# Two copies of gate inputs change their places in a recurrence of two groups

## The edit

On ScalarE the third gate's copy leaves the place behind its own sigmoid; it now stands between the two activations and the high part, one slot later, and is made for the other group. On VectorE the copy for the other two gates leaves the place behind the state product and stands between cell sum and state product of the same group. No operation is added or left out.

```diff
                         nc.scalar.activation(gate[:, g, I_], psGI[g][:, 0, 0:D], ACT.Sigmoid).then_inc(q[g]["i_ready"], 1)
+                        if 0 <= m < r.steps - 1:
+                            fill_o(o, m + 1)
                         if k < r.steps:
                             keep_hi(o, k)
                         act.wait_ge(q[g]["o_made"], n + 1)
                         nc.scalar.activation(gate[:, g, O_], psO[g][:, 0:D], ACT.Sigmoid).then_inc(q[g]["o_ready"], 1)
-                        if i + 1 < r.steps:
-                            fill_o(g, i + 1)
...
                         nc.vector.tensor_tensor(c[:, g], ig[:, g], before, ALU.add).then_inc(q[g]["c_ready"], 1)
+                        if i + 1 < r.steps:
+                            fill_gi(g, i + 1)
                         dve.wait_ge(q[g]["tanh_ready"], n + 1)
                         if r.full(i) and (i > 0 and r.full(i - 1)):
                             dve.wait_ge(q[g]["os_ready"], r.kept(i - 1) + 1)
                         nc.vector.tensor_tensor(h[:, g], gate[:, g, O_], tc[:, g], ALU.mult).then_inc(q[g]["h_ready"], 1)
-                        if i + 1 < r.steps:
-                            fill_gi(g, i + 1)
```

## The program it belongs to

```python
def step(carry, xs):
    h, c = carry
    xi_t, xf_t, xg_t, xo_t = xs
    i_t = jax.nn.sigmoid(xi_t + h @ V_i)
    g_t = jnp.tanh(xg_t + h @ V_c)
    o_t = jax.nn.sigmoid(xo_t + h @ V_o)
    c_new = h * c + i_t * g_t
    h_new = o_t * jnp.tanh(c_new)
    return ((h_new, c_new), h_new)
(_, _), hs = lax.scan(step, (h0, c0), (xi, xf, xg, xo))
```

## Baseline

| what | before |
|---|---|
| time, median of 3 runs | 3912.92 us (3911.91 to 3916.52) |
| the profiled execution's own time | 3905.99 us |
| its span | 3904.2 us |
| granted TensorE clock, share of full speed | 0.977 |
| state products (line 1922), two in a row | start at 3606.30 and 3609.20 us, 2.90 us apart |
| high parts (line 1876), ScalarE | 0.37 us each, ended at 3604.72 us |
| cell sum (line 1918) of 3605.17 us | 0.41 us, ended at 3605.58 us |

### One profiled run, no edit

One profiled execution on the slowest core, in us unless ns is written; L12 is line 12 of the kernel. 1 busy time (PEld: TensorE's weight loads), 2 busy tenths in 40 slices (PEclk: granted clock), 3 DMA queues, 4 the chain that ended last, 5 costly groups with the idle time before them and its releaser, 6 DMA issues. The chain is left out here.

```text
span 3904.2 us, 82334 instructions
## 1 busy us (share of the span) xinstructions
PE 3518.3 (90%) x30903; PEld 2983.8 (76%) x30903; DVE 2901.9 (74%) x4329; ACT 2431.1 (62%) x6248; POOL 1323.2 (34%) x740
## 2 busy tenths in 40 slices
PE   8878888888869979999999979999999978888887
PEld 7755555555559968888888868888888867788886
DVE  4659999999958854777777755777777766777787
ACT  4537888888845545666666645665666632677776
POOL 0009999999935532000000011000000023222254
PEclk9989999999989989999999989999999989999999
DMA  5564111211123332000000021000000046555475
GB/s 150 188 194 111 43 43 38 64 43 43 41 67 120 119 105 76 17 17 17 17 17 12 12 75 44 17 17 17 17 17 12 12 158 207 163 138 135 138 222 167
DMA packets 204759, 303.87 MB, mean 78 GB/s; under 512 B 18464, under 2 KB 156576, under 8 KB 201376
## 3 DMA queue, kind: packets, MB, share of 16 engines
q1 hardware_dynamic: 195232, 291.51, 25.0%
q10 hardware_dynamic: 9216, 8.39, 0.6%
HBM read 199.18 MB, written 100.66 MB: 77 GB/s over the span
## 5 line engine op out<-in xcount | busy, mean ns | idle before, releaser
L729 POOL TENSOR_TENSOR mx_big<-mp_lvs,mx_big 128x1280 f32<-128x1280 f32 (+1 forms) x224 | 710.1, 3243 | 291.0 <-ACT mp_lvs L649 288.7
L704 DVE TENSOR_TENSOR mx_big<-mp_psL,mx_big 128x2816 f32<-128x2816 f32 (+1 forms) x224 | 690.9, 3138 | 20.8 <-PE mp_psO L594 15.7
L656 ACT ACTIVATE mp_cut<-mp_psO,mx_mask 128x128 f32<-128x128 f32 x2048 | 551.2, 404 | 138.7 <-PE mp_psO L594 108.1
L594 PE MATMUL mp_psO<-mx_big,mp_pair 128*16 128x256 f32 x8192 | 498.9, 383 | 107.8 <-DVE mx_big L704 85.4
L1368 PE MATMUL sv_psO<-at_v_hi,sv_p_hi 128*128 128x258 f32 x2048 | 583.5, 285 | 13.4 <-DVE sv_p_lo L1456 10.3
L1368 PE MATMUL sv_psO<-at_v_lo,sv_p_hi 128*128 128x258 f32 x2048 | 578.3, 282 | 0.0
L1368 PE MATMUL sv_psO<-at_v_hi,sv_p_lo 128*128 128x258 f32 x2048 | 578.0, 282 | 0.0
L1387 ACT COPY sv_S<-sv_psS 128x512 f32<-128x512 f32 x512 | 300.5, 587 | 378.4 <-PE sv_psS L1342 278.0
L594 PEld LDWEIGHTS mp_psO<-mx_big,mp_pair 128*16 128x16 f32 x8192 | 326.8, 126 | 244.0 <-DVE mx_big L704 136.6
L1431 DVE TENSOR_TENSOR sv_run<-sv_run,sv_S 128x512 f32<-128x512 f32 x448 | 318.1, 710 | 248.6 <-ACT sv_S L1387 248.1
L1456 DVE TENSOR_TENSOR sv_p_lo<-sv_S,sv_p_hi 128x512 fp32r<-128x512 f32 x512 | 354.1, 692 | 108.3 <-ACT sv_p_hi L1396 107.6
(11 more groups left out here) (265 smaller groups left out, 7834.8 us busy)
## 6 DMA issues: line engine op xcount, KB each, us to landing
re_xg<-xg SPq DMA_DIRECT2D x192, 384.0 KB, 3.3
xg<-ga_xg SPq DMA_DIRECT2D x32, 768.0 KB, 3.9
att<-mx_big SPq DMA_DIRECT2D x16, 1024.0 KB, 6.2
mp_pair<-att SPq DMA_DIRECT2D x128, 128.0 KB, 3.0
mx_big<-rv SPq DMA_DIRECT2D x14, 1024.0 KB, 11.4
fr_xr<-in_x SPq DMA_DIRECT2D x16, 512.0 KB, 4.7
fr_xl<-in_x SPq DMA_DIRECT2D x32, 256.0 KB, 4.1
rv<-fr_rvs SPq DMA_DIRECT2D x16, 512.0 KB, 3.2
```

Of the source, the lines that this page charges most:

```text
L594: mm = pe.matmul(psO[32 * j:32 * j + 2 * H, c % 2, q, :], pair[:, s, :, :, c * YC + y], Z[:, c % 2, y, :], start=True, stop=True, tile_pos ...
L656: ins = nc.scalar.activation(cut[:, s, c, :, h * DK:(h + 1) * DK], psO[:, c % 2, :, h * DK:(h + 1) * DK], ACT.Copy, scale=mask[:, h:h + 1])
L704: nc.vector.tensor_tensor(Z[:, c % 2, 0:m], psL[:, s, 0:D].unsqueeze(1).broadcast_to([P, m, D]), rv_place(big, seventh, b, c)[:, 0:m], ALU ...
L729: nc.gpsimd.tensor_tensor(Z[:, c % 2, m:YC], lvs[:, s, :].unsqueeze(1).broadcast_to([P, YC - m, D]), rv_place(big, seventh, b, c)[:, m:YC] ...
```

## Measured

Change in run time: -0.46%.

The changed kernel takes 3896.39 us, against 3913.22 us for the kernel before on the same chip: ratio 0.9954, 95% interval 0.9943 to 0.9964. It is 17 us faster by these medians and 18 by the ratio; 34 us had been forecast.

What follows compares the result with a forecast made beforehand. No engine is full; one chain of waits through TensorE, ScalarE and VectorE sets the 2.90 us slot. A 0.26 us gain, partly given back, leaves 0.185 us over 191 slots, 35 us rounded to 34: 3879 us, 3865 to 3894.

Steps and rivals of the forecast that it cites:

- First failed step: Whole recurrence: each of 191 slots gets 0.185 us shorter, 35 us in all, rounded down to 34.
- Second failed step: ScalarE ahead of the high part: slot shrinking by x makes it x - 0.11 late, turning 0.26 us into 0.185.
- Tanh of the cell would start as soon as the cell sum is complete: ScalarE, each slot: tanh can start about 0.06 us behind the cell sum, some 0.21 us earlier.
- The low part and the cell sum would move ahead by 0.07 us: VectorE: low part waits only for the high part, starts some 0.07 us earlier, and the cell sum moves too.
- The two-gate copy in VectorE's idle time might hold the state product: VectorE: product held to 3606.48 or so, slot some 0.06 us longer, kernel 3925 us; chance of slower 0.04.
- The clock: Follow-up runs' theory, not in the prediction: granted clock under 1.00 in the recurrence takes the gain; no chance given.

## Review

### Why the forecast had the right sign and twice the size

The forecast was 34 us less from a slot shorter by 0.185 us in all 191 slots; measured were 17 us (ratio 0.9954, 0.9943 to 0.9964). The main cause of the gain is the third-gate copy gone from between the third gate's sigmoid and tanh of the cell: moved alone it gives the whole of it (ratio 0.9951, 0.9934 to 0.9968), while the two-gate copy moved alone gives none (0.9999, 0.9990 to 1.0009). The gain is half as large as forecast because it comes in two passes of three, and there at 0.115 us a slot. Two steps of the forecast failed.

- **First failed step: "Over 191 slots that is 35 us."** The rows came from pass 2 and were applied to all three passes. In pass 3, 64 slots, GpSimd also adds the residual for the output. Its addition takes 0.92 us, VectorE's cell sum starts during it and ends 0.28 us behind it, and so takes 0.62 us instead of 0.41. The slot there was 2.900 us before and is 2.905 us with the change. With that addition cut to 16 columns the changed kernel's cell sum takes 0.41 us, a pass-3 slot 2.785 us, and the time falls by 7.7 us to 3887.97 us; the same cut in the kernel before leaves its slot at 2.900 us.
- **Second failed step: the copy moved on ScalarE gives back only 0.075 of a gain of 0.26 us a slot.** The gain was about right, the place of the loss too; the loss was twice as large. The state's high part, which ScalarE splits off right behind the moved copy, comes 0.15 us later behind the turn (TensorE's transpose of the state) than before: 0.18 us behind its end instead of 0.03. The forecast let the activations ahead of the moved copy follow the other group's turn, so that the delay would be the shortening less 0.11 us. They follow the gate products instead, and these start 0.05 us behind the end of the other group's high part, which the same copy has made late. That closes a ring: high part, gate products, candidate's tanh, sigmoid, moved copy, next high part, 0.44 + 1.49 + 0.28 + 0.26 + 0.31 = 2.78 us, the measured slot, and the state product is not in it. Put right behind tanh of the cell instead, where it leaves this ring, the third-gate copy gives slots of 2.69 us in passes 1 and 2 and 3886.12 us in all, with the same work.
- **What each step cost.** The first to the last state product take 15 us less, 20 us short of the forecast's 35. How these 20 us divide depends on which step is put right first. At the forecast's own 0.185 us a slot, pass 3 is 12 us, and the 0.07 us too much in the other 127 slots 9 us. By the run with the small addition, pass 3 is 7.7 us, and 0.07 us in all 191 slots are 13 us.
- **Tanh of the cell would start as soon as the cell sum is complete.** Right: in passes 1 and 2 of the changed kernel it starts 0.04 us behind the sum's end, where it was 0.27 us.
- **The low part and the cell sum would move ahead by 0.07 us because the two-gate copy is away.** The size came true by luck: the low part starts 0.42 us behind the high part's start instead of 0.49, but it does so as well with the two-gate copy back in its old place, and with that copy moved alone nothing moves. It was not this copy that held the low part, but input times candidate, the operation ahead of it, which ends 0.28 us behind GpSimd's product of state and cell; without the copy ahead of it, it starts sooner and only lasts longer, 0.78 us instead of 0.58. In the changed kernel the high part comes later, and little or nothing is left of that wait.
- **The two-gate copy in VectorE's idle time might hold the state product and make the kernel slower.** It does hold the product in the changed kernel, which starts 0.48 us behind tanh instead of 0.45, but without effect on the slot: with the copy put back behind the product the slot is 2.78 us all the same. The forecast's figures for this case leave a gap: a product held to 3606.48 us instead of 3606.30 is 0.18 us late, and no step is given that makes 0.06 of it.
- **The clock.** It took no part: the granted clock is 1.00, the higher level, 2.4 GHz, in every stretch read from 3340 to 3836 us, in both kernels.

### What to carry to other kernels

Where engines work in turns, look for every closed ring of waits and add each up; an operation moved into another engine's idle time can close a ring that passes by the one that was shortened. Ask at each operation that is made late which engines it releases, and follow all of them, not only the one on the old path. Read a loop's rows in each of its phases before multiplying by the number of turns: a phase with one more operation can have another limit right beside the one removed.

### What the runs showed of the hardware

VectorE's operations with both inputs in SBUF were held by GpSimd's additions and products that had begun before them. In the traces of both kernels they ended 0.28 to 0.29 us behind GpSimd's end in every slot where they started during its operation: 62 cell sums of pass 3 (0.62 us in most slots instead of 0.41), and 189 products of input gate and candidate. The longer GpSimd still had to run, the longer they lasted, in most slots of passes 1 and 2 0.50 us (changed), 0.58 (before) and 0.78 (with the two-gate copy moved alone). The profile shows the time held as busy time of VectorE, not as idle time. The low part, which reads one input from PSUM, ran 0.41 us beside the same 0.92 us addition.

The Trainium skill, "SBUF — State Buffer", section "Who interferes with whom", says that a VectorE instruction with two SBUF inputs contends with a GpSimd instruction that reads SBUF, and one with at most one SBUF input, outside the 2-port performance modes, does not. In its section "Summary: rules for kernel authors" it says that the second one to issue "fully blocks until the first finishes". The trace agrees as far as the ends go: the addition started at 3762.37 us and ended at 3763.29, and the cell sum, recorded from 3762.95, ended at 3763.57 us. As 0.28 us is less than the 0.41 that it takes alone, some of its 0.41 us passes while it is held; no row shows which part.
